# Experts run inside the block of the time mixing, their tiles fetched by GpSimd, the expert chosen on VectorE alone

## The chip, the cores and the metric

One Trainium2 chip; the kernel runs on one core of it. The metric is the time of one execution on the device in microseconds. TensorE does the matmuls, VectorE and ScalarE the element-wise work, GpSimd some element-wise work and transfers, SyncE nothing but transfers in this kernel. Each engine has a program of its own and runs it in order; semaphores tie the programs together.

## The reference

Two layers over 16 sequences of 256 tokens with 128 features, fp32. Each sublayer's output is added to its input and layer-normalised. Layer 0 is a time mixing (RWKV: a recurrence over the tokens, then a channel mixing), and then a mixture of 8 experts in which each token goes to one. Layer 1 is a linear attention and a soft mixture of experts with 512 slots. What the change touches is the mixture of layer 0:

```python
logits = jnp.einsum('bsd,de->bse', x, router_w) + router_b
probs = jax.nn.softmax(logits, axis=-1)
top1 = jnp.argmax(probs, axis=-1)
out = jnp.zeros_like(x)
for i in range(E):
    h = jnp.einsum('bsd,df->bsf', x, w1[i]) + b1[i]
    a, g = jnp.split(h, 2, axis=-1)
    y = jnp.einsum('bsh,hd->bsd', a * jax.nn.sigmoid(g), w2[i]) + b2[i]
    out = out + jnp.where((top1 == i)[..., None], y, 0.0)
```

## The kernel before

The kernel has three blocks of programs, one after the other, with a boundary at which all engines meet.

**Block 1: time mixing and routing.** Two sequences make a turn; there are 8 turns. Four parts of different turns run in one step of a pipeline (`pipeline`): N (first normalisation, turn s + 2), M (time mixing, s + 1), C (channel mixing, s) and R (routing, s - 1). The last two steps have only the parts C and R, and only R. In R, TensorE makes the logits (L485). VectorE takes their maximum (L812) and marks the candidates, the experts whose logit reaches it (L816). GpSimd multiplies the marks by a preference (L665), VectorE takes the largest (L822), the first best, and marks the chosen expert (L826). TensorE counts with a triangle of ones how many tokens before this one chose the same expert (`ranks`, L438 and L442), and VectorE adds the counts of the turns before (`places`, L834). GpSimd picks each token's own place (L691, L696), turns it into a row number (L702) and scatters the four tiles of the turn to `sorted_x` in HBM, each expert having a region of its own there (L711, four indirect transfers). GpSimd also makes the scale of each normalisation (`to_rstd`, L648 to L653), for N, C and M. After the last turn VectorE works out the tables: which expert (`tile_expert`) and which row of `sorted_x` (`tile_row`) each of 40 tiles has. SyncE writes zeros behind each expert's tokens (L395, 8 stores).

**Block 2: experts.** Two tiles of 128 tokens make a step, 20 steps, 39 tiles in use. A step's parts are T (transpose the tiles of step s + 2, L1099, and copy them on ScalarE, L1127), F (16 matmuls by w1 for each tile of step s + 1, L1092; sigmoid on ScalarE, L1121; product on VectorE, L1151) and S (8 matmuls by w2, L1082; addition on VectorE, L1143; store). SyncE asks for everything in this order in each step:

```python
row = row_of(s + 2, u)
settle(sp, xg_turned[u], s + 3, sp_passed)
sp.dma_start(xg[u][:, :], sorted_x[bass.ds(row, P), :]).then_inc(xg_loaded[u], 16)
...
settle(sp, lin_ready[u], s + 1, sp_passed)
load_w1(s + 2, h, u)
...
sp.wait_ge(y_rows_ready[u], s + 2)
sp.dma_start(sorted_y[bass.ds((s * U + u) * P, P), :], y_rows[u][:, :]).then_inc(y_stored[u], 16)
```

each of the three for both tiles (u = 0, 1) before the next (L1041, L1058, L1050). `row_of` and `load_w1` read a register from a table. There is one `xg` buffer for each u, and two of w1 for each u (even and odd steps); w1 is asked for by the expert of the tile, 512 KB each. VectorE waits before each addition until the store of the step before has landed.

**Block 3: layer 1.** It is not changed.

Of the kernel before, what the change touches and what calls it, by code (L numbers as in the profile page):

```python
# [73 lines left out]
def two_layer_kernel(nc, x_in, vecs_in, rows_in, consts_in, w, out):  # L74
# [26 lines left out]
    with ctx:  # L101
# [51 lines left out]
        tile_row = sb("tile_row", [P, XTILES], I32)  # L153
# [102 lines left out]
        preferred = sb("preferred", [P, TURN_TILES, E], scope=rw)  # L256
        first_best = sb("first_best", [P, TURN_TILES], scope=rw)
# [4 lines left out]
        slot_now = sb("slot_now", [P, TURN_TILES], I32, scope=rw)  # L262
        stage = bufs("stage", [P, NT, D])
# [18 lines left out]
        candidates_ready = sem("candidates_ready", rwkv_sems)  # L282
        preferred_ready = sem("preferred_ready", rwkv_sems)
# [32 lines left out]
        def pipeline(eng, step):  # L316
# [11 lines left out]
            for s in range(TURNS - 2, TURNS + 1):  # L328
                step(live(s), *place(s))

        with nc.Block() as block:

            @block.sync
            def _(sp):
# [57 lines left out]
                sp.wait_ge(end_rows_ready, 1)  # L392
                for e in range(E):
                    row = sp.value_load(end_row[0:1, e:e + 1], min_val=0, max_val=E * REGION - P)
                    sp.dma_start(sorted_x[bass.ds(row, P), :], zeros[:, :]).then_inc(zeroed_sem, 16)  # L395

            @block.tensor
            def _(pe):
# [10 lines left out]
                def step(parts, n, m, c, r):  # L409
# [101 lines left out]
                    if "R" in parts:  # L511
                        ranks()
                    if "M" in parts:
                        time_mixing_out(1)
# [4 lines left out]
                last.then_inc(slot_turned, 1)  # L519

            @block.scalar
            def _(act):
# [96 lines left out]
                pipeline(act, step)  # L619
                act.wait_ge(slot_turned, 1)  # L620
                act.activation(slot_cols[:, :], bank(0, 1), ACT.Copy)

            @block.gpsimd
            def _(pool):
# [31 lines left out]
                def step(parts, n, m, c, r):  # L656
                    p1 = Chain(pool, pool_rwkv[1], n, 3 * U)
                    p2 = Chain(pool, pool_rwkv[2], m, 3 * U)
                    p3 = Chain(pool, pool_rwkv[3], c, 3 * U)
                    if "N" in parts:  # L660
                        for u in range(U):
                            to_rstd(p1, 1, EPS_TM, n, u)
                    if "R" in parts:
# [24 lines left out]
                    if "R" in parts:  # L688
                        q = Chain(pool, pool_place, r, 6)
                        pool.wait_ge(places_ready, r + 1)  # L690
                        q.step(pool.tensor_tensor(own_place[:, :, :], place[:, 0:TURN_TILES, :],  # L691
                                                  chosen[:, 0:TURN_TILES, :], ALU.mult))
                        half = E // 2
                        while half:
                            q.wait()
                            q.step(pool.tensor_tensor(own_place[:, :, 0:half], own_place[:, :, 0:half],  # L696
                                                      own_place[:, :, half:2 * half], ALU.add))
                            half //= 2
                        q.wait()
                        if follows(r):  # L700
                            settle(pool, scattered, r * 16 * TURN_TILES, pool_passed)
                        pool.tensor_copy(slot_now[:, :], own_place[:, :, 0]).then_inc(slots_ready, 1)  # L702
                        q.step(pool.tensor_copy(place_f[:, bass.ds(r * TURN_TILES, TURN_TILES)], own_place[:, :, 0]))
                        q.step(pool.tensor_copy(first_of[:, bass.ds(r * TURN_TILES, TURN_TILES)], first_best[:, :]))
                        q.close()
                        settle(pool, slots_ready, r + 1, pool_passed)
                        for u in range(U):
                            settle(pool, stage_ready[u], r * 16 + 32, pool_passed)
                            for j in range(NT):
                                t = u * NT + j  # L710
                                pool.indirect_dma_start(sorted_x,  # L711
                                                        bass.IndirectOffsetOnAxis(ap=slot_now[:, t:t + 1], axis=0),
                                                        stage[u][:, j, :], None).then_inc(scattered, 16)

                pipeline(pool, step)

            @block.vector
            def _(dve):
# [101 lines left out]
                def first_candidate(q, r):  # L820
                    dve.wait_ge(preferred_ready, r + 1)
                    q.step(dve.tensor_reduce(first_best[:, :], preferred[:, :, :], AX, ALU.max))  # L822
# [145 lines left out]

        rw.close()
        layer0.close()  # L970

# [835 lines left out]
```

## Time and profile before

| | us |
|---|---|
| median of three runs | 760.89 (759.53 to 762.59) |
| the profiled execution | 758.21 |
| its span, first to last instruction | 756.3 |
| TensorE busy in it | 657.2 (87%) |
| VectorE busy | 463.7 (61%) |
| ScalarE busy | 368.4 (49%) |
| GpSimd busy | 256.5 (34%) |

The busy shares are means over stages that differ. The rows further down name an engine (PE is TensorE, PEld its weight load, DVE VectorE, ACT ScalarE, POOL GpSimd, SPq the queue of SyncE), a line of the program, an operation and its tiles. Times of rows are from the start of the span.

### The profile page before, as it was taken

Reading aid. Unit: us, or ns where it says so; the run is one execution under the profiler, and the core shown is the slowest. Engines: PE = TensorE matmul, PEld = TensorE weight load, DVE = VectorE, ACT = ScalarE, POOL = GpSimd, SP = SyncE. Lnnn points to the kernel's source line nnn. Section 1 sums busy time; section 2 is a strip of 40 time slices with the busy share of each in tenths; the row PEclk is TensorE's granted clock in tenths of the full one; section 3 lists DMA queues with packets and bytes.
Section 4 is the critical chain, followed back from the end, with each engine's and each line's share of the span. In section 5 each row is a group of like instructions: output and inputs, shape, how many; then the busy total and the mean of one; then the engine's idle time right before and its main releaser. Section 6 shows DMA issues by size and latency. Waiting matters only on the chain. (4 is left out here: it accounts for less than half of the span.)

```text
span 756.3 us, 14708 instructions
## 1 busy us (share of the span) xinstructions
PE 657.2 (87%) x4043; PEld 523.5 (69%) x4044; DVE 463.7 (61%) x1378; ACT 368.4 (49%) x818; POOL 256.5 (34%) x555
## 2 busy tenths in 40 slices
PE   4599989989670589889878899999999999999995
PEld 3488778878560588888864467777777777777773
DVE  5888788887532244434424667777777767777632
ACT  4478777778440234433411255454554444455442
POOL 3333856576545000000014433333443333343200
PEclk9699999989895699999999999999999999999999
DMA  4171111211112366666530000000000000000000
GB/s 136 37 216 54 59 49 40 64 55 41 34 38 69 134 198 184 182 201 201 174 118 17 8 8 15 15 14 14 8 13 10 10 14 14 14 15 8 8 8 14
DMA packets 44081, 47.51 MB, mean 63 GB/s; under 512 B 5200, under 2 KB 36240, under 8 KB 44048
## 3 DMA queue, kind: packets, MB, share of 16 engines
q1 hardware_dynamic: 42000, 42.91, 18.9%
q0 software_dynamic: 2048, 4.20, 1.9%
q8 instruction: 15, 0.25, 0.1%
q14 instruction: 18, 0.15, 0.1%
HBM read 35.10 MB, written 7.80 MB: 57 GB/s over the span
## 5 line engine op out<-in xcount | busy, mean ns | idle before, releaser
L1092 PE MATMUL banks<-xg_cols,w 128*128 128x128 f32 x624 | 80.8, 285 | 9.5 <-DMA w<-w_dram 8.8
L1092 PEld LDWEIGHTS banks<-xg_cols,w 128*128 128x128 f32 x624 | 75.8, 199 | 12.4 <-issue 11.8
L1121 ACT ACTIVATE gate<-banks,b_cols 128x128 f32<-128x128 f32 x156 | 44.6, 368 | 77.5 <-PE banks L1092 77.5
L1151 DVE SCALAR_TENSOR_TENSOR hidden<-banks,b_cols,gate 128x128 f32<-128x128 f32 x156 | 43.9, 344 | 38.8 <-ACT gate L1121 19.5
L1331 PE MATMUL banks<-ffn_w,act_cols 128*128 128x128 f32 x512 | 66.2, 278 | 0.7 <-ACT act_cols L1477 0.7
L1331 PEld LDWEIGHTS banks<-ffn_w,act_cols 128*128 128x128 f32 x512 | 60.7, 192 | 8.4 <-issue 6.8
L1325 PE MATMUL banks<-slots_cols,ffn_w 128*128 128x512 f32 x128 | 64.1, 606 | 0.8 <-ACT slots_cols L1492 0.8
L1525 POOL MEMSET v_rows<- 128x2 f32 x2 | 0.2, 102 | 151.4 <-POOLq L1025 151.4
L1477 ACT ACTIVATE act_cols<-banks 128x512 f32<-128x512 f32 x64 | 38.2, 597 | 26.9 <-PE banks L1325 26.8
L1082 PE MATMUL banks<-w,hidden 128*128 x312 | 43.2, 282 | 6.5 <-DVE hidden L1151 3.8
L1082 PEld LDWEIGHTS banks<-w,hidden 128*128 128x128 f32 x312 | 38.2, 193 | 10.1 <-issue 9.9
L401 PE MATMUL banks<-consts,normed 128*128 128x128 f32 x96 | 19.2, 314 | 28.7 <-ACT normed L533 28.6
L1143 DVE TENSOR_TENSOR y_rows<-banks,b_rows 128x128 f32<-128x128 f32 x39 | 11.4, 291 | 50.7 <-DMA sorted_y<-y_rows 41.8
L1543 POOL TENSOR_TENSOR rstd_b<-mean_var_b,eps 128x2 f32<-128x2 f32 x16 | 3.1, 196 | 114.8 <-DVE mean_var_b L1612 114.8
L406 PE MATMUL banks<-h_cols,cm_Wk_now 128*128 128x256 f32 x128 | 39.5, 391 | 0.0
L407 PE MATMUL banks<-h_cols,cm_Wk_before 128*128 128x256 f32 x128 | 38.9, 386 | 0.0
L648 POOL TENSOR_TENSOR rstd<-mean_var,eps 128x2 f32<-128x2 f32 x48 | 12.1, 251 | 77.2 <-DVE mean_var L748 77.1
L711 POOL DMA_INDIRECT sorted_x<-stage,slot_now x32 | 33.0, 1031 | 13.7 <-issue 13.7
L651 POOL TENSOR_TENSOR rstd<-rstd,neg_half 128x2 f32<-128x2 f32 x48 | 35.5, 739 | 4.0
L401 PEld LDWEIGHTS banks<-consts,normed 128*128 128x128 f32 x96 | 12.4, 158 | 34.4 <-ACT normed L533 26.2
L1532 POOL DMA_INDIRECT y_got<-sorted_y,y_idx x32 | 32.4, 1011 | 9.3 <-issue 7.5
L1516 ACT ACTIVATE combine<-banks 128x1024 f32<-128x1024 f32 x16 | 16.4, 1024 | 39.2 <-PE banks L1448 39.2
(235 smaller groups left out, 1652.4 us busy)
## 6 DMA issues: line engine op xcount, KB each, us to landing
w<-w_dram SPq DMA_DIRECT2D x40, 512.0 KB, 4.3
xg<-sorted_x SPq DMA_DIRECT2D x40, 64.0 KB, 1.9
sorted_y<-y_rows SPq DMA_DIRECT2D x39, 64.0 KB, 4.0
x_in_rows<-x_dram SPq DMA_DIRECT2D x16, 128.0 KB, 2.2
x_res<-x_dram SPq DMA_DIRECT2D x16, 128.0 KB, 2.4
xa<-normed SPq DMA_DIRECT2D x16, 128.0 KB, 2.2
stage<-normed SPq DMA_DIRECT2D x16, 128.0 KB, 2.1
out_dram<-final SPq DMA_DIRECT2D x16, 128.0 KB, 1.8
```

Of the source, the lines that this page charges most:

```text
L406: pe.matmul(dst, now[:, lo:hi], h[:, 1:T + 1], start=True, stop=False)
L407: return pe.matmul(dst, before[:, lo:hi], h[:, 0:T], start=False, stop=True)
L651: p.step(pool.tensor_tensor(rstd[u][:, :], rstd[u][:, :], neg_half[:, 0:NT], ALU.pow))
L711: pool.indirect_dma_start(sorted_x, bass.IndirectOffsetOnAxis(ap=slot_now[:, t:t + 1], axis=0), stage[u][:, j, :], None).then_inc(scattere ...
L1082: last = pe.matmul(dst, hidden[u][:, c, :], w2[:, bass.ds(e2, 1), c, :].squeeze(1), start=(c == 0), stop=(c == XC - 1))
L1092: last = pe.matmul(bank(u, k, c * P, (c + 1) * P), w1[parity][u][:, lo:lo + P], xg_cols[u][:, :], start=True, stop=True)
L1121: act.activation(gate[u][:, c, :], bank(u, 2, c * P, (c + 1) * P), ACT.Sigmoid, bias=b1_cols[:, bass.ds(e1 * GC + XC + c, 1)]).then_inc(ga ...
L1151: last = dve.scalar_tensor_tensor(hidden[u][:, c, :], bank(u, 1, c * P, (c + 1) * P), b1_cols[:, bass.ds(e1 * GC + c, 1)], gate[u][:, c, : ...
L1325: pe.matmul(banks[:, 6 + c % 2, :], ffn_w1[:, c * P:(c + 1) * P], slots_cols[ub][:, :], start=True, stop=True).then_inc(S["hid_ready"][ub], 1)
L1331: last = pe.matmul(banks[:, 6, s * D:(s + 1) * D], act_cols[ub][:, c, s * P:(s + 1) * P], ffn_w2[:, c, :], start=(c == 0), stop=(c == HC - 1))
L1477: act.activation(act_cols[ub][:, c, :], banks[:, 6 + c % 2, :], ACT.Gelu).then_inc(S["gelu_ready"][ub], 1)
L1532: pool.indirect_dma_start(y_got[u][:, j, :], None, sorted_y, bass.IndirectOffsetOnAxis(ap=y_idx[u][:, j:j + 1], axis=0)).then_inc(S["y_gat ...
```

## The change

Block 2 goes away as a block. Each engine's program of the experts (`experts_sync`, `experts_tensor`, `experts_scalar`, `experts_vector`, `experts_gpsimd`) follows its program of the time mixing directly, and a semaphore `tables_ready` stands in the place of the boundary. The tiles `xg` are fetched by GpSimd. SyncE keeps stores and w1; for each u the store comes first, and then w1 of step s + 3, as soon as the matmuls of step s + 1 have left its buffer. Half of the zero stores go to ScalarE's queue. The product of candidates and preferences moves from GpSimd to VectorE, in the place of its own input. In the last step but one GpSimd searches places and scatters ahead of the scales, and TensorE ranks ahead of the last channel matmuls; in the last step VectorE searches the places. The clearing of the first block's semaphores moves to the end of GpSimd's program of the experts.

```diff
+        def zero_behind(eng, experts):
+            eng.wait_ge(end_rows_ready, 1)
+            for e in experts:
+                row = eng.value_load(end_row[0:1, e:e + 1], min_val=0, max_val=E * REGION - P)
+                eng.dma_start(sorted_x[bass.ds(row, P), :], zeros[:, :]).then_inc(zeroed_sem, 16)
+
+        def experts_sync(sp):
+            def step(parts, s, h):
+                for u in range(U):
+                    if "S" in parts and u < pairs_of(parts, "S"):
+                        sp.wait_ge(y_rows_ready[u], s + 2)
+                        sp.dma_start(sorted_y[bass.ds((s * U + u) * P, P), :], y_rows[u][:, :]
+                                     ).then_inc(y_stored[u], 16)
+                    if "W" in parts and not (isinstance(s, int) and (s + 3) * U + u >= USED_TILES):
+                        settle(sp, lin_ready[u], s + 2, sp_passed)
+                        load_w1(s + 3, (h + 1) % 2, u)
...
+            sp.wait_ge(tables_ready, 1)
+            for turn in range(2):
+                for u in range(U):
+                    load_w1(turn, turn, u)
+            step("W", -1, 1)
...
+        def experts_gpsimd(pool):
+            def step(parts, i, h):
+                s = i * 2 + h
+                if "T" in parts:
+                    for u in range(U):
+                        settle(pool, xg_turned[u], s + 3, pool_passed)
+                        row = pool.value_load(tile_rows[0:1, bass.ds((s + 2) * U + u, 1)],
+                                              min_val=0, max_val=SORTED_ROWS - P)
+                        pool.dma_start(xg[u][:, :], sorted_x[bass.ds(row, P), :]).then_inc(xg_loaded[u], 16)
+
+            pool.wait_ge(tables_ready, 2)
+            pool.wait_ge(scattered, 16 * TILES)
+            pool.wait_ge(zeroed_sem, 16 + 16 * E)
+            expert_pipeline(pool, step)
+            pool.wait_ge(y_rows_ready[0], 2)
+            numbers = [made.num for made in used_semaphores]
+            assert numbers == list(range(numbers[0], numbers[0] + len(numbers)))
+            pool.sem_clear(range(numbers[0], numbers[-1] + 1))
...
-                sp.wait_ge(end_rows_ready, 1)
-                for e in range(E):
-                    row = sp.value_load(end_row[0:1, e:e + 1], min_val=0, max_val=E * REGION - P)
-                    sp.dma_start(sorted_x[bass.ds(row, P), :], zeros[:, :]).then_inc(zeroed_sem, 16)
+                zero_behind(sp, range(E // 2))
+                experts_sync(sp)
...
                     if "M" in parts:
                         time_mixing_out(0)
+                    elif "R" in parts:
+                        ranks()
...
+                zero_behind(act, range(E // 2, E))
                 act.wait_ge(slot_turned, 1)
                 act.activation(slot_cols[:, :], bank(0, 1), ACT.Copy)
+                experts_scalar(act)
...
-                    if "R" in parts:
-                        pool.wait_ge(candidates_ready, r + 1)
-                        pool.tensor_tensor(preferred[:, :, :], candidate[:, :, :],
-                                           preference.unsqueeze(1).to_broadcast([P, TURN_TILES, E]), ALU.mult
-                                           ).then_inc(preferred_ready, 1)
...
+                    if "R" in parts and "M" not in parts:
+                        if "C" in parts:
+                            find_places()
+                        scatter()
...
+                def preferences(q):
+                    q.wait(4)
+                    q.step(dve.tensor_tensor(candidate[:, :, :], candidate[:, :, :],
+                                             preference.unsqueeze(1).to_broadcast(wide), ALU.mult))
...
+                def choice(q, r):
+                    q.wait(6)
+                    if follows(r):
+                        dve.wait_ge(pool_place, (r - 1) * PLACE_STEPS + 1)
...
+                def own_places(q):
+                    dve.wait_ge(places_ready, TURNS)
+                    dve.wait_ge(pool_place, (TURNS - 1) * PLACE_STEPS)
+                    q.wait(q.step(dve.tensor_tensor(own_place[:, :, :], place[:, 0:TURN_TILES, :],
+                                                    chosen[:, 0:TURN_TILES, :], ALU.mult)))
+                    q.wait(q.step(dve.tensor_reduce(last_place[:, :], own_place[:, :, :], AX, ALU.add)))
+                    dve.wait_ge(scattered, 16 * TURN_TILES * (TURNS - 1))
+                    dve.tensor_copy(slot_now[:, :], last_place[:, :]).then_inc(slots_ready, 1)
+                    dve.tensor_copy(place_f[:, TILES - TURN_TILES:TILES], last_place[:, :])
```

## Rows read from the trace of the kernel before

**Rows 1.** Busy time by stage, us (instructions), granted clock, DMA share, GB/s

```profile
core 0: us, PE busy (x) PEld busy (x) DVE busy (x) ACT busy (x) POOL busy (x), PEclk, DMA share, GB/s
66.69:89.73 23.04, 21.65 (x139) 19.07 (x138) 20.25 (x56) 18.58 (x46) 12.99 (x30) 1.00 0.15 44
89.73:114.22 24.49, 21.86 (x130) 18.86 (x129) 20.44 (x56) 18.15 (x44) 15.90 (x39) 0.93 0.17 54
...
233.25:255.28 22.03, 1.94 (x7) 1.08 (x7) 5.55 (x19) 1.24 (x4) 5.84 (x11) 0.50 0.46 149
260.72:383.46 122.74, 109.80 (x903) 103.73 (x902) 50.73 (x180) 47.22 (x182) 0.00 (x0) 0.99 0.62 185
383.46:392.60 9.14, 5.38 (x44) 4.79 (x41) 3.58 (x13) 2.00 (x9) 0.00 (x0) 0.98 0.36 116
```

**Rows 2.** Who waited for whom over the span: us, times, longest

```profile
DVE y_rows L1143 <- DMA sorted_y<-y_rows: 41.8, 18, 3.7
...
DVE first_best L822 <- POOL preferred L665: 11.2, 6, 5.5
```

**Rows 3.** The same view, from 40 to 200 us alone

```profile
DVE first_best L822 <- POOL preferred L665: 5.3, 4, 1.4
```

**Rows 4.** Timeline of the change-over: start, us, engine, line, [idle before]

```profile
215.78 3.94 PE L501 MATMUL banks<-cm_wv,k_sq 128*128 128x128 f32 x32
...
219.86 0.20 POOL L648 TENSOR_TENSOR rstd<-mean_var,eps 128x2 f32<-128x2 f32 x1 [8.26 <-DVE mean_var L748]
...
224.82 0.25 POOL L691 TENSOR_TENSOR own_place<-place,chosen 128x32 f32<-128x32 f32 x1
...
226.75 0.19 DVE L816 TENSOR_TENSOR candidate<-logits,best 128x32 f32<-128x32 f32 x1
...
231.17 0.95 POOL L711 DMA_INDIRECT sorted_x<-stage,slot_now  x1 [0.30 <-issue]
232.14 0.27 POOL L665 TENSOR_TENSOR preferred<-candidate,consts 128x32 f32<-128x32 f32 x1
...
233.25 0.20 DVE L834 TENSOR_TENSOR place<-banks,place 128x40 f32<-128x40 f32 x1 [0.40 <-PE banks L442]
...
236.05 8.05 SPq L395 DMA_DIRECT2D sorted_x<-zeros  x8
...
240.41 0.97 POOL L711 DMA_INDIRECT sorted_x<-stage,slot_now  x1 [0.30 <-issue]
...
245.25 3.68 SPq L1058 DMA_DIRECT2D w<-w_dram  x4
...
254.29 0.69 PE L1099 MATMUL banks<-consts,xg 128*128 128x128 f32 x2 [9.41 <-DMA xg<-sorted_x]
```

**Rows 5.** Timeline of SyncE's queue: one step of the experts, and the next

```profile
289.59 1.67 SPq L1041 DMA_DIRECT2D xg<-sorted_x  x2
292.36 1.58 SPq L1058 DMA_DIRECT2D w<-w_dram  x2
294.15 0.91 SPq L1050 DMA_DIRECT2D sorted_y<-y_rows  x2
296.06 1.64 SPq L1041 DMA_DIRECT2D xg<-sorted_x  x2
```

**Rows 6.** Timeline of TensorE in the experts, where nothing waits

```profile
290.18 1.06 PE L1082 MATMUL banks<-w,hidden 128*128 x8
...
291.07 1.95 PE L1092 MATMUL banks<-xg_cols,w 128*128 128x128 f32 x16
...
292.86 0.38 PE L1099 MATMUL banks<-consts,xg 128*128 128x128 f32 x2
```

**Rows 7.** Transfers: engine, count, KB each, median us from issue to landing

```profile
w<-w_dram SPq DMA_DIRECT2D x40, 512.0 KB, 4.3
...
sorted_y<-y_rows SPq DMA_DIRECT2D x39, 64.0 KB, 4.0
```

**Rows 8.** GpSimd's scatters: ns min/median/max, and us to landing

```profile
L711 POOL DMA_INDIRECT sorted_x<-stage,slot_now x32: 954/966/1213, 84.8 to 240.4; - x32
...
DMA to landing us min/median/max: 2.2/2.3/3.6
```

More of the change, by code:

```diff
@@ L329, in pipeline, with bufs @@
                 step(live(s), *place(s))
+        ex = ExitStack()
+        def bufs(name, shape, dt=F32, scope=ex):
+            return [sb(f"{name}{u}", shape, dt, scope) for u in range(U)]
+        w1 = [bufs(f"w1_{parity}", [P, GLU]) for parity in range(2)]
+        xg = bufs("xg", [P, D])
+        xg_cols = bufs("xg_cols", [P, P])
+        gate = bufs("gate", [P, XC, P])
+        hidden = bufs("hidden", [P, XC, P])
+        y_rows = bufs("y_rows", [P, D])
+        tables_ready = sem("tables_ready", expert_sems)
@@ new lines, in two_layer_kernel, with expert_pipeline, live @@
+        gate_ready = pair("gate_ready", expert_sems)
+        hidden_ready = pair("hidden_ready", expert_sems)
+        down_ready = pair("down_ready", expert_sems)
+        y_rows_ready = pair("y_rows_ready", expert_sems)
+        STEPS = XTILES // U
+        USED_TILES = TILES + E - 1
+        def expert_pipeline(eng, step):
+            def live(s):
+                return "".join(part for part, k in (("T", 2), ("F", 1), ("S", 0)) if 0 <= s + k < STEPS)
+            for s in (-2, -1):
+                step(live(s), s // 2, s % 2)
+            with eng.Fori(0, (STEPS - 2) // 2) as i:
+                step("TFS", i, 0)
+                step("TFS", i, 1)
+            for s in (STEPS - 2, STEPS - 1):
+                step(live(s), s // 2, s % 2)
@@ new lines, in experts_gpsimd, with step @@
+        def experts_gpsimd(pool):
+            def step(parts, i, h):
+                s = i * 2 + h
+                if "T" in parts:
+                    for u in range(U):
+                        settle(pool, xg_turned[u], s + 3, pool_passed)
[10 more added lines that the diff above has]
+            pool.sem_clear(range(numbers[0], numbers[-1] + 1))
@@ L659, in step, with find_places, scatter @@
                     p3 = Chain(pool, pool_rwkv[3], c, 3 * U)
+                    def find_places():
+                        q = Chain(pool, pool_place, r, PLACE_STEPS)
+                        pool.wait_ge(places_ready, r + 1)
+                        if follows(r):
+                            settle(pool, pool_place, r * PLACE_STEPS, pool_passed)
+                        q.step(pool.tensor_tensor(own_place[:, :, :], place[:, 0:TURN_TILES, :],
+                                                  chosen[:, 0:TURN_TILES, :], ALU.mult))
+                        half = E // 2
+                        while half:
+                            q.wait()
+                            q.step(pool.tensor_tensor(own_place[:, :, 0:half], own_place[:, :, 0:half],
+                                                      own_place[:, :, half:2 * half], ALU.add))
+                            half //= 2
+                        q.wait()
+                        if follows(r):
+                            settle(pool, scattered, r * 16 * TURN_TILES, pool_passed)
+                        pool.tensor_copy(slot_now[:, :], own_place[:, :, 0]).then_inc(slots_ready, 1)
+                        q.step(pool.tensor_copy(place_f[:, turn_tiles], own_place[:, :, 0]))
+                        q.close()
+                    def scatter():
+                        settle(pool, slots_ready, r + 1, pool_passed)
+                        for u in range(U):
+                            settle(pool, stage_ready[u], r * 16 + 32, pool_passed)
+                            for j in range(NT):
+                                t = u * NT + j
+                                pool.indirect_dma_start(sorted_x,
+                                                        bass.IndirectOffsetOnAxis(ap=slot_now[:, t:t + 1], axis=0),
+                                                        stage[u][:, j, :], None).then_inc(scattered, 16)
                     if "N" in parts:
@@ L687, in step @@
                                            ).then_inc(slot_rms_ready, 1)
[L688 to L713, printed above, removed]
+                    if "R" in parts and "M" in parts:
+                        find_places()
+                        scatter()
                 pipeline(pool, step)
+                experts_gpsimd(pool)
             @block.vector
@@ L914, in step @@
                         candidates(qr)
+                        preferences(qr)
                         first_candidate(qr, r)
-                        choice(qr)
-                    if qr:
+                        choice(qr, r)
+                        places(r)
+                    if parts == "R":
+                        own_places(qr)
+                    elif qr:
                         qr.close()
@@ L969, in two_layer_kernel @@
+                experts_vector(dve)
+        ex.close()
         rw.close()
         layer0.close()
[L975 to L985 removed]
```

330 lines of the change are left out of this document (136 added, 194 removed).

## Prediction

> **What bounds the kernel now.** I read the busy time by stage first [rows 1]. They give two turns of the time mixing (two sequences each), the change-over to the experts, and the experts' loop with its end. In a turn TensorE is busy for 21.6 of 23.0 us, in the next for 21.9 of 24.5, VectorE for some 20: two engines near their limit, in one order. In the change-over TensorE works 1.9 of 22.0 us at the low clock (granted 0.50): nothing there is bound by arithmetic, it is a chain of waits. In the experts' loop TensorE has 109.8 of 122.7 us, GpSimd nothing at all.
>
> Then the waits [rows 2]: VectorE waits 11.2 us in six places for GpSimd's product of candidates and preferences, and 41.8 us for the stores of the experts' results to land. Four of the six, 5.3 us, lie in the turns between 40 and 200 us, up to 1.4 each [rows 3]; the longest, 5.5, at the change-over. The first turn of [rows 1] had none and took 23.04 us; the next four had one each and took 98.33 together, from 89.73 to 188.06, the first of them 24.49. So the wait is on the path: it goes straight into the turn.
>
> The timeline of the change-over [rows 4] shows the chain: the last candidates are there at 226.94, GpSimd is in four scatters until 232.12 and multiplies only then; places at 233.25, last scatter issued at 240.41, eight zero stores on SyncE from 236.05 to 244.10, a block boundary, four w1 loads, and only then the tiles; first transpose at 254.29.
>
> Last, the loop of the experts. SyncE issues six transfers a step in fixed order [rows 5]: two tiles 1.67, two w1 1.58, two stores 0.91 us, with some 2.3 us of gaps, 6.47 us from one step's tiles to the next. The step itself takes 122.74 / 18 = 6.82 us [rows 1] (18 steps from the transpose of one to the same of the last). TensorE alone would need less: in [rows 6], where nothing waits, 8 matmuls of w2 take 0.89 us, 16 of w1 1.79, two transposes 0.25, so a step is 2 x (0.89 + 1.79) + 0.25 = 5.61 us. So SyncE's issue order holds the step, not TensorE.
>
> **The change part by part.**
>
> *Choice of the expert.* GpSimd's product becomes one more VectorE instruction of 0.19 us (the same form as the one at 226.75), about 0.11 when it runs behind another; six turns: 0.7 us more. What goes is the wait, 5.3 us in four turns [rows 3]. Gain 5.3 - 0.7 = 4.6. Bounds: 0, if TensorE (busy 94%) takes up the slack, and 98.33 - 4 x 23.04 = 6.2, if every turn becomes like the first [rows 1]. I take 4.6, since the first turn ran at 23.04 with all its TensorE work. The added wait for GpSimd's reading of the previous turn's choice costs nothing: GpSimd reads it at the end of the preceding step, and this covers it; if the scatter were half a turn late, all of VectorE would queue behind it. The copy of the first choice (0.18 us on GpSimd) goes and nothing waits for it.
>
> *Last two turns.* The ranks of turn 6 go ahead of the 32 matmuls that begin at 215.78 [rows 4]; five small matmuls, at 0.11 each as in [rows 6] 0.6 us at most. Their places are then there at about 216.2; search and scatter take the 7.3 us that they took before (from 224.82 to 232.12), so until 223.5. The statistics of the last turn, which GpSimd began at 219.86, queue behind them, 3.6 us late; GpSimd then runs its two sets without a gap, and I take 3.1 for what reaches the last candidates: 226.9 becomes 230.0. From there three VectorE instructions (0.22 apart) and the ranks: places at 231.3 instead of 233.25. Gain here 2.0. The search moves from GpSimd to VectorE: three short instructions, 0.7 us, ahead of the table; so the table gains 1.2 only, and the last scatter is issued at about 237.0 instead of 240.41, landed 2.3 later [rows 8], 239.3.
>
> *Zero stores and block boundary.* SyncE issues eight in 8.05 us [rows 4]. Half go to ScalarE's queue, both from about 234.2, done at 238.5, landed before 240. ScalarE's slot copy and bias copy queue behind its four; they end near 239.6, when the first tile is not yet there, which hides them; without that cover they would cost their 0.9 us. SyncE then asks for w1 from 239 (four in 3.7 us, as at 245.25), the first landing 4.3 later [rows 7], 243.3.
>
> *First tiles.* GpSimd waits for scatters and zeros (240), looks up the row, issues: I take 0.7 for the look-up (a w1 issue with one costs 1.58 / 2, a store without one 0.91 / 2, and the pairs differ by 0.67 [rows 5]) and 3.0 to landing. First transpose near 243.9 against 254.29: gain 10.4 for the whole change-over, the 2.0 above among it. Bounds: 2, if only the places move and the rest follows as before, and 12, if the tile comes 3.0 us after the last scatter.
>
> *The loop.* SyncE keeps two stores and two w1 loads: 0.91 + 1.58 and gaps, under 4 of the 6.5 us. A w1 buffer is asked for as soon as its 16 matmuls end and used two steps later, over 10 us for a landing of 4.3 [rows 7]: it goes off the path. A store no longer stands behind tiles, so it is issued about 1.5 us into the step and has 5 us for its 4.0 [rows 7]. What is late next is the tile: one buffer for each of the two, free after its transpose, needed again 5.4 us later. GpSimd's loop is wake-up 0.4 (a transpose and a semaphore), look-up 0.7, issue 1.3 (0.97 [rows 8] and 0.30 idle, as at 231.17 [rows 4]), second look-up 0.7, landing 2.3 to 3.6 [rows 8]: 5.4 to 6.7 us. No row shows a plain transfer on GpSimd, so these indirect ones stand in. The step is between 5.6 (fetch hidden) and 6.7 (fetch sets it); the loop with a landing of 3.0 is 6.1, and only the second tile of a step is late, so I take 5.95. Gain 18 x (6.82 - 5.95) = 15.7; bounds 18 x 0.12 = 2.2 and 18 x 1.2 = 22.
>
> *End of the loop.* 9.14 us now [rows 1]. Without waits: transposes, 0.89 + 1.79 + 0.89, activations and product 1.3, 0.89, addition and store about 1.5, so 7.1. Gain 2.0; bounds 0 and 2.5. Clearing the semaphores moves to GpSimd's end, where GpSimd is idle: nothing. The second layer is the same code.
>
> Sum: 4.6 + 10.4 + 15.7 + 2.0 = 32.7 us off the profiled 758.2, so 725.5. The runs' median is 2.7 above the profiled execution: 728.
>
> **The rivals.**
>
> *A step that transfers set (about 744).* If the 6.82 us came from the traffic and not from SyncE's order, 17.0 us of the sum stay and 15.7 go: 760.9 - 17.0 = 744. For it: stores land 4.0 us after issue behind w1, against 2.3 for a scatter [rows 7, 8]. Against it: the loop's transfers keep the DMA engines busy for 0.62 of the time [rows 1], and SyncE's issues fill 6.47 of the step. The Trainium skill (DMA: Bandwidth & Descriptors, Issuing engines are not separate DMA queues) says that transfers from different engines end on the same 16 DMA engines and that spreading them saves only the issue time, usually small beside the transfer. By that rule the step would stay and 744 be the time; here the issue time is not small, so I give it little.
>
> *A fetch that sets the step (about 742).* GpSimd's loop at its slow end, 6.7 us, every step: 760.9 - 17.0 - 2.2 = 742. For it: only one buffer a tile, and w1 always in flight now. Against it: that the longest landing of 32 was 3.6 [rows 8].
>
> *Slower than before.* The same fetch, but so long that it eats the other gains: 17.0 / 18 = 0.94, so from a step of 7.8 us on, 8.0 to be measurably slower; the fetch would have to take 1.3 us more than its slow end. At a step of 8.6 it is 760.9 - 17.0 + 18 x 1.8 = 776. Its mechanism would be GpSimd held up by VectorE while it prepares a transfer. The rows bear little of it out: with VectorE over 80% busy the 32 scatters took 0.95 to 1.21 us [rows 1, 8]. The Trainium skill (SBUF — State Buffer, SBUF: two separate sides) warns of it: a transfer issued by GpSimd can starve while VectorE runs certain fast copies. By that rule the fetch would stall wherever VectorE copies in SBUF; the spread above shows 0.25 us at most.
>
> **How the numbers follow.** Forecast 0.70, traffic 0.12, slow fetch 0.14, slower 0.04. The bounds together would give 718 and 757; they hardly all fall on one side. From 717 to 746 the range holds the forecast and most of the next two. A change under 0.5% (3.8 us) is what a measurement here can't tell from none: faster 0.95, same 0.02, slower 0.03.
>
> **What would show it.** Right: turns of 23.1 us without VectorE waiting for GpSimd; the first transpose of the experts 28 us after the 32 matmuls that begin at 215.78, not 38.5; a step of 5.6 to 6.2 with TensorE waiting for tiles, not for w1, and VectorE hardly for stores. Wrong: a step over 6.5, with TensorE waiting for the tile's DMA (GpSimd) or for w1 (traffic); or turns still at 24.5, with another wait in the place of the old one.

## The result and the profile after

The changed kernel takes 735.89 us, the median of 4 runs (732.58 to 742.24), against 761.03 for the kernel before (759.53 to 762.59): the ratio is 0.9679, 95% interval 0.9626 to 0.9732. Forecast were 728 and a range of 717 to 746. The profiled run is the longest of the four, 742.24 us with a span of 740.5. A later run of the same kernel (below) gives a second profile: 733.91 us, the median of its five runs, span 732.2. Both are used; "first" and "second profile" mean these two. The line numbers are those of the changed kernel.

The stages, as in [rows 1], of the first profile: two turns, places to tiles, loop of the experts, its end, and two stretches of the second layer.

```profile
core 0: us, PE busy (x) PEld busy (x) DVE busy (x) ACT busy (x) POOL busy (x), PEclk, DMA share, GB/s
67.63:91.24 23.61, 21.64 (x129) 18.64 (x128) 20.42 (x58) 18.02 (x44) 11.75 (x28) 0.93 0.14 43
91.24:115.06 23.82, 22.97 (x150) 20.77 (x149) 20.55 (x57) 19.20 (x47) 15.69 (x37) 1.00 0.18 56
229.12:245.01 15.89, 1.66 (x7) 0.88 (x6) 6.00 (x23) 0.99 (x3) 5.13 (x6) 0.50 0.57 190
251.11:366.01 114.90, 105.26 (x902) 102.39 (x901) 51.08 (x180) 47.36 (x182) 19.59 (x36) 0.99 0.62 200
366.01:373.42 7.41, 5.37 (x44) 4.79 (x43) 3.13 (x11) 2.04 (x9) 0.04 (x2) 1.00 0.10 29
373.42:393.42 20.00, 16.65 (x44) 7.83 (x44) 4.93 (x20) 1.73 (x4) 8.42 (x16) 0.91 0.08 23
393.42:440.50 47.08, 41.57 (x196) 26.19 (x195) 29.50 (x87) 16.30 (x28) 17.10 (x28) 0.96 0.02 6
```

The same of the second profile: loop, end, and the second layer's first stretches.

```profile
249.35:361.37 112.02, 103.85 (x902) 100.79 (x901) 51.03 (x180) 47.25 (x182) 19.60 (x36) 1.00 0.62 205
361.37:368.60 7.23, 5.37 (x45) 4.79 (x43) 3.13 (x11) 2.03 (x9) 0.04 (x2) 1.00 0.10 29
368.60:388.60 20.00, 16.29 (x47) 7.50 (x48) 6.30 (x24) 1.95 (x5) 8.42 (x16) 1.00 0.08 23
388.60:435.68 47.08, 42.01 (x215) 27.54 (x214) 29.22 (x90) 17.40 (x30) 17.09 (x28) 1.00 0.02 6
```

Between marks that both kernels have, this is where the time came from (us; minus is gained):

| stage | forecast | first profile | second |
|---|---|---|---|
| start to the logits of turn 6 | -4.6 | -2.4 | -4.3 |
| those logits to the first expert transpose | -10.4 | -8.1 | -7.8 |
| first to second step's transpose | 0 | +1.0 | +0.8 |
| the loop, 18 steps | -15.7 | -7.8 | -10.7 |
| last transpose to the second layer's first matmul | -2.0 | -1.9 | -2.1 |
| second layer | 0 | +3.5 | +0.1 |
| sum | -32.7 | -15.8 | -24.1 |

The second layer is the same code. In the first profile its first 67 us have a granted clock of 0.91 and 0.96, in the second 1.00: that difference lies between two runs of one kernel, not in the change. What has to be explained is the loop and, smaller, the way to the first tile.

**The change-over.** Timeline of the first profile, as [rows 4].

```profile
213.47 3.82 PE L703 MATMUL banks<-cm_wv,k_sq 128*128 128x128 f32 x32
...
221.32 0.21 POOL L853 TENSOR_TENSOR rstd<-mean_var,eps 128x2 f32<-128x2 f32 x1
...
229.12 0.20 DVE L1054 TENSOR_TENSOR place<-banks,place 128x40 f32<-128x40 f32 x1 [0.40 <-PE banks L642]
...
231.06 3.72 ACTq L384 DMA_DIRECT2D sorted_x<-zeros  x4
231.12 3.71 SPq L384 DMA_DIRECT2D sorted_x<-zeros  x4
...
234.81 0.95 POOL L892 DMA_INDIRECT sorted_x<-stage,slot_now  x1 [0.30 <-issue]
...
235.71 3.76 SPq L399 DMA_DIRECT2D w<-w_dram  x4
...
238.67 0.59 POOL L522 DMA_DIRECT2D xg<-sorted_x  x1 [2.90 <-issue]
...
243.70 0.45 PE L443 MATMUL banks<-consts,xg 128*128 128x128 f32 x1 [13.37 <-DMA xg<-sorted_x]
```

The reader is to see the order w1, then tile: four loads of 512 KB are issued from 235.71, the first tile of 64 KB at 238.67, and it comes 5.0 us later. The second tile comes 1.3 us behind the first; TensorE waits for it too, 0.86 us, and that is most of what the third row of the table has lost.

**The loop.** Timeline of TensorE and GpSimd, one long and one short step of the first profile.

```profile
302.34 0.27 PE L443 MATMUL banks<-consts,xg 128*128 128x128 f32 x1
...
303.15 0.33 PE L443 MATMUL banks<-consts,xg 128*128 128x128 f32 x1 [0.54 <-DMA xg<-sorted_x]
...
304.00 0.54 POOL L522 DMA_DIRECT2D xg<-sorted_x  x1 [3.67 <-PE banks L443]
...
304.61 1.15 PE L426 MATMUL banks<-w,hidden 128*128 x8 [1.13 <-issue]
305.32 0.54 POOL L522 DMA_DIRECT2D xg<-sorted_x  x1 [0.77 <-issue]
...
310.06 0.38 PE L443 MATMUL banks<-consts,xg 128*128 128x128 f32 x2
...
310.28 1.06 PE L426 MATMUL banks<-w,hidden 128*128 x8
...
315.64 0.38 PE L443 MATMUL banks<-consts,xg 128*128 128x128 f32 x2
```

The steps alternate, here 7.72 and 5.58. In the long one TensorE waits 0.54 for the second tile, and then stands idle 1.13 more before the w2 matmuls, put down to "issue": to nothing that this view shows. Its waits from 251 to 352 us:

```profile
PE banks L426 <- issue: 7.0, 8, 1.2
PE banks L443 <- DMA xg<-sorted_x: 1.7, 3, 0.9
```

No engine waits there for w1, and VectorE's wait for the stores [rows 2] is gone. The unnamed idle is four times the named one, and it also stands in steps without a named wait (0.3 to 1.0 there). Theory A: the fetch into one buffer holds the loop, and the unnamed idle is its consequence. Theory B: the loop's return costs TensorE 1.0 to 1.3 us every second step, whatever the tiles do.

### The profile page after: what moved, and what is told of

The parts are those of the page before. It is cut to its first block and busy times, and to the rows that moved or that the text cites. A ratio compares the mean times of both kernels' runs of the same rounds, so it can differ in the third digit from the quotient of the medians.

```text
span 740.5 us, 14606 instructions
## 1 busy us (share of the span) xinstructions
PE 655.2 (88%) x4043; PEld 524.0 (71%) x4044; DVE 465.5 (63%) x1390; ACT 368.6 (50%) x818; POOL 271.7 (37%) x574
## 5 line engine op out<-in xcount | busy, mean ns | idle before, releaser
L463 ACT ACTIVATE gate<-banks,b_cols 128x128 f32<-128x128 f32 x156 | 44.5, 367 | 68.9 <-PE banks L436 68.9
L522 POOL DMA_DIRECT2D xg<-sorted_x x40 | 21.8, 546 | 106.4 <-issue 95.5
L853 POOL TENSOR_TENSOR rstd<-mean_var,eps 128x2 f32<-128x2 f32 x48 | 10.3, 215 | 76.5 <-DVE mean_var L961 76.4
L1492 PE MATMUL banks<-processed,combine 128*128 128x129 f32 x256 | 32.8, 281 | 0.8 <-DVE processed L1750 0.8
```

The source lines that it names most:

```text
L463: act.activation(gate[u][:, c, :], bank(u, 2, c * P, (c + 1) * P), ACT.Sigmoid, bias=b1_cols[:, bass.ds(e1 * GC + XC + c, 1)]).then_inc(ga ...
L1492: last = pe.matmul(banks[:, 7, j * N129:(j + 1) * N129], combine[ub][:, s, j * P:(j + 1) * P], processed[ub][:, s, :], start=(s == 0), sto ...
```

## The experiments

All ratios are to the kernel before, run beside them (757.8 to 760.4 us on the chips used).

**Tiles a step ahead.** Two buffers a tile, fetched a step earlier. (To make room for their semaphores, two others of the set-up, ahead of the loop, are shared.)

```diff
-xg = bufs("xg", [P, D])
+xg = [bufs(f"xg_{parity}", [P, D]) for parity in range(2)]
-settle(pool, xg_turned[u], s + 3, pool_passed)
+settle(pool, xg_turned[u], s + 2, pool_passed)      # not at the first step
-pool.dma_start(xg[u][:, :], ...
+pool.dma_start(xg[h][u][:, :], ...
```

> The changed kernel with each expert tile fetched one step earlier into one of two buffers by the step's parity. Theory A, that the expert loop is now held by a fetch that starts only when the one buffer is free and lands about 5.9 us later: with the fetch's start a whole step earlier its landing is covered, TensorE no longer waits for tiles, both halves of a pair of steps go to about 5.6 us, the eighteen loop steps from 114.9 us to 101 to 105 us, the whole about 10 to 14 us less than the changed kernel (723 to 726). Theory B, that TensorE loses 1.0 to 1.3 us at each return of its loop whatever the tiles do: only the few waits for tiles of 0.3 to 0.5 us go, the long half of the pair stays at 6.7 to 6.8, the loop takes 111 to 113 us, the whole 2 to 4 us less (732 to 734). Theory T, that the transfers' traffic sets the step: no change in the step, and w1 or the stores become the wait.

Measured: 724.35 us (723.50 to 725.88), ratio 0.9538 (0.9498 to 0.9578). All 18 steps take 5.58. The loop by stage:

```profile
251.24:351.64 100.40, 100.40 (x902) 100.40 (x901) 51.06 (x180) 47.03 (x182) 18.51 (x34) 1.00 0.73 228
```

TensorE is busy all the time, with the loop's returns unchanged: B falls, and so does the transfers' traffic as the bound (228 GB/s here, 185 before, [rows 1]).

```profile
L369 PEldq COMPARE_BRANCH  x1: 225/225/225, 303.2 to 303.2; - x1
L415 PEldq TENSOR_LOAD <-tile_expert x1: 309/309/309, 303.6 to 303.6; - x1
```

and with the tiles ahead (271 to 274 us), with the transposes and the w2 matmuls that follow:

```profile
L367 PEldq COMPARE_BRANCH  x1: 218/218/218, 271.9 to 271.9; - x1
L413 PEldq TENSOR_LOAD <-tile_expert x1: 316/316/316, 272.3 to 272.3; - x1
273.55 0.38 PE L441 MATMUL banks<-consts,xg 128*128 128x128 f32 x2
273.77 1.06 PE L424 MATMUL banks<-w,hidden 128*128 x8
```

With the tile ahead, branch and look-up are over before the transposes start, while older matmuls still run. With the late tile they start only when it has landed: the transpose begins at 303.15, the branch at 303.2, the look-up at 303.6, the w2 matmuls at 304.61. In every step of the loop in which TensorE stood idle ahead of those matmuls (first profile, the run with longer turns and the one with the look-ups first, both below) the look-up had begun 0.85 to 1.02 us before them; in the steps without idle, 1.1 to 1.9 (in one, 1.0).

**Longer turns.** Six steps in each turn of the loop on four engines, three turns for nine.

```diff
-with eng.Fori(0, (STEPS - 2) // 2) as i:
-    step("TFS", i, 0); step("TFS", i, 1)
+with eng.Fori(0, (STEPS - 2) // 6) as j:
+    for k in range(3):
+        step("TFS", j * 3 + k, 0); step("TFS", j * 3 + k, 1)
```

> The changed kernel with three pairs of steps written out in each turn of the expert loop on TensorE, ScalarE, VectorE and GpSimd, so three turns in place of nine; SyncE's loop is as it was. Theory A (one buffer, the tile's landing): the step after a return is long because the tile is late, so without returns the steps level out at the fetch's own 5.9 us, the loop stays within 2 us of 114.9 or gains little (105 to 113), with TensorE waiting for tiles in most steps. Theory B (TensorE pays 1.0 to 1.3 us at each return): six returns fewer give 6 to 8 us, the loop takes 107 to 109 us, and the long step is seen in every sixth step only, 6.7 to 6.8 us; the whole 728 to 730.

Measured: 735.12 (732.61 to 736.30), ratio 0.9671 (0.9627 to 0.9714): no gain. The loop is 112.13 us, the second profile's 112.02. The steps no longer alternate (six of 5.6, the others 5.8 to 7.5), but their mean is 6.23 (6.22 there), as A says. Timeline of TensorE in a step without a return before it:

```profile
269.41 0.70 PE L444 MATMUL banks<-consts,xg 128*128 128x128 f32 x2 [0.43 <-DMA xg<-sorted_x]
270.82 1.15 PE L427 MATMUL banks<-w,hidden 128*128 x8 [0.71 <-issue]
```

After a wait for a tile TensorE still loses 0.71 here (0.66 to 0.79 in three such steps), and 1.12 to 1.23 where a return stands behind the wait (five steps of the two profiles): the return is worth some 0.4 of it. With the tiles ahead it costs nothing.

**Both together.** The two edits above.

> The two before together: tiles a step ahead and three turns of six steps. If A and B both hold, the step is 5.6 us and only two or three steps of 6.7 remain: the loop takes 102 to 104 us, the whole 723 to 726. If A alone holds, it equals the run with the tiles ahead; if B alone, it equals the run with longer turns. If transfers set the step (theory T), the loop stays above 110 us.

Measured: 725.03 (723.15 to 726.53), ratio 0.9551 (0.9512 to 0.9590), loop 100.46: as with the tiles ahead alone.

**The look-ups first.** One buffer, but the rows of both tiles are looked up before GpSimd waits.

```diff
+rows = [pool.value_load(tile_rows[...(s + 2) * U + u...]) for u in range(U)]
 for u in range(U):
     settle(pool, xg_turned[u], s + 3, pool_passed)
-    row = pool.value_load(tile_rows[...])
-    pool.dma_start(xg[u][:, :], sorted_x[bass.ds(row, P), :])
+    pool.dma_start(xg[u][:, :], sorted_x[bass.ds(rows[u], P), :])
```

> The changed kernel, one buffer a tile as there, but GpSimd looks up both rows of a step before it waits for the buffers, so that only the issues and the landing stand between a transpose and the next tiles. If theory A holds (the fetch sets the step: in the trace after the change issue 1.65 us after the first transpose, the second 1.35 behind it, landing 3.0, 6.0 in all), this takes about 0.7 us off the first issue and 0.7 off the second, the fetch goes to some 4.6 to 5.2 us and hides in the step: steps of 5.6, the loop 100 to 104 us, the whole 723 to 727, the same as with a second buffer. If the late part is the transfer itself (or the look-ups cost less than I read), the loop stays at 108 us or more and the whole at 731 to 736.

Measured: 732.10 (729.16 to 732.76), ratio 0.9645 (0.9621 to 0.9668), between the two sides: loop 107.83, steps of 5.58 and of 6.2 to 6.7, nearly in turn. Timeline of two fetches, each with the transposes that use it and the w2 matmuls behind them, and the tiles' landing from 275 to 300 us:

```profile
276.91 1.22 POOL L522 DMA_DIRECT2D xg<-sorted_x  x2 [4.26 <-PE banks L443]
...
282.09 0.38 PE L443 MATMUL banks<-consts,xg 128*128 128x128 f32 x2
...
282.31 1.06 PE L426 MATMUL banks<-w,hidden 128*128 x8
...
283.16 1.23 POOL L522 DMA_DIRECT2D xg<-sorted_x  x2 [5.03 <-PE banks L443]
...
287.67 0.38 PE L443 MATMUL banks<-consts,xg 128*128 128x128 f32 x2
...
288.73 1.15 PE L426 MATMUL banks<-w,hidden 128*128 x8 [0.69 <-issue]
```

```profile
DMA to landing us min/median/max: 3.2/3.5/3.9
```

TensorE no longer waits for a tile in this stretch, yet it loses 0.33 to 0.7 in every second step. The first fetch shown has its second tile there at 280.8 (issued at 277.6, landed 3.2 later), 1.3 us before the transposes, and nothing is lost; the second at 287.1, 0.6 before, and 0.69 is lost. Of the twelve fetches from 252 to 323 us, five had landed at least 1.2 us before their transposes, and none was followed by idle; seven had landed later than 0.9 before them (one of them after), and all were, by 0.3 to 0.7. So a tile that lands just in time is still too late. In the run with tiles ahead they land longer (3.6) but some 5 us before their use, and nothing is lost.

**SyncE fetches the tiles**, as before the change, into one buffer:

```diff
 def step(parts, s, h):            # SyncE
+    for u in range(U):
+        row = sp.value_load(tile_rows[...])
+        settle(sp, xg_turned[u], s + 3, sp_passed)
+        sp.dma_start(xg[u][:, :], sorted_x[bass.ds(row, P), :])
```

> The changed kernel, but SyncE fetches the expert tiles, two at the head of each step ahead of the stores and w1 loads, into the same single buffers; GpSimd fetches none. If SyncE's order held the step before (the prediction's reason for giving tiles to GpSimd), the step returns to 6.6 to 7.0 us, TensorE waiting for tiles: the loop takes 119 to 126 us, the whole 4 to 11 us more than the changed kernel (740 to 747). If the loop's gain came from w1 being asked for earlier and the stores ahead of it, the step stays at 6.2 to 6.4 and the whole at 735 to 738. If GpSimd's fetch is itself the slow one (look-up, its own issue, landing), SyncE's is no longer and the step is 5.6 to 6.1: 724 to 733.

**SyncE fetches them a step ahead**, the same with two buffers:

> As the run with tiles a step ahead in two buffers, but SyncE issues them at the head of its step, GpSimd fetches none. Six issues a step on SyncE took 1.67 + 1.58 + 0.91 = 4.2 us and some 2.3 us of gaps before. If those gaps were waits for the tile's one buffer, they go, 4.2 us fit into a step of 5.6, and the loop takes 100 to 103 us, the whole 724 to 727: then it is the second buffer and not the engine that is worth the gain. If the order holds (each transfer waits for its turn behind a store that waits for VectorE), the step stays at 6.2 to 6.8 and the loop at 112 to 122 us, the whole at 736 to 746.

Measured: one buffer 745.48 (742.80 to 748.60), ratio 0.9832 (0.9800 to 0.9864), loop 118.27; two buffers 744.84 (741.11 to 749.10), ratio 0.9793 (0.9760 to 0.9827), loop 121.85. My estimate that six issues fit into 5.6 us was wrong. SyncE's queue in the second of these runs:

```profile
275.56 1.58 SPq L391 DMA_DIRECT2D xg<-sorted_x  x2
277.37 0.35 SPq L399 DMA_DIRECT2D sorted_y<-y_rows  x1
278.67 0.34 SPq L407 DMA_DIRECT2D w<-w_dram  x1
279.21 0.35 SPq L399 DMA_DIRECT2D sorted_y<-y_rows  x1
280.50 0.34 SPq L407 DMA_DIRECT2D w<-w_dram  x1
282.25 1.60 SPq L391 DMA_DIRECT2D xg<-sorted_x  x2
```

and all that it waited for in the loop's 121.85 us:

```profile
SPq L399 <- DVE y_rows L497: 5.7, 6, 2.4
SPq L71 <- PE banks L448: 2.2, 3, 1.0
```

From one step's tiles to the next are 6.69 us, with hardly a wait: a w1 load comes 1.3 after the store in front, the next step's tiles 1.75 after the last load. These gaps are SyncE's own work; the loop without the waits listed is 6.3 us a step, over TensorE's 5.58. On SyncE the second buffer is worth nothing that these runs can tell (the two intervals overlap; the two loops don't compare, since the profiled runs are the fastest of the one kernel and the slowest of the other), on GpSimd 11 us: the step of 5.58 takes both.

**w1 asked for as late as before** (tiles ahead on GpSimd):

```diff
-settle(sp, lin_ready[u], s + 2, sp_passed); load_w1(s + 3, (h + 1) % 2, u)   # behind the store
+settle(sp, lin_ready[u], s + 1, sp_passed); load_w1(s + 2, h, u)             # ahead of both stores
```

> As the run with tiles a step ahead (GpSimd), but SyncE asks for w1 as before the change, two steps ahead at the head of its step and ahead of the stores, not as soon as the buffer is free. w1 lands 3.4 to 4.3 us after its issue; asked for at the head of a step of 5.6 us and used at the head of the next, it is there in time if nothing stands in front of it: no change, loop 100 to 102 us, the whole 724 to 726. If the earlier request is needed, TensorE waits for w1 in most steps, the step goes to 6 us and more, the whole to 731 and more.

Measured: 723.76 (723.47 to 726.61), ratio 0.9531 (0.9504 to 0.9558), loop 101.16. The stores are late again (VectorE waits 16.0 us for them from 251 to 352 us), at no cost. The earlier request is not what the loop gained by.

**w1 held behind the first tiles**, in the changed kernel and with the tiles ahead:

```diff
 for turn in range(2):
+    if turn:
+        for u in range(U):
+            sp.wait_ge(xg_loaded[u], 16)
     for u in range(U):
         load_w1(turn, turn, u)
```

> The changed kernel, in which SyncE's loads of w1 for the second pair of tiles wait until the first two tiles have landed. Theory C, that the first tiles landed 5 us after their issue because w1's loads of 1 MB in all were in front of them on the same DMA engines: the tiles land after about 3 us, the first transpose comes about 28 us after the last projection's first matmul in place of 30.2, 2 us less in all (734), if w1 of the second pair isn't late for it. Rival: the first landing is slow for another reason (the first reads of rows that have just been written): the first transpose stays at 30 us, no change or up to 1 us more.

> Tiles a step ahead in two buffers and w1 for the second pair held until the first tiles have landed. Theory C (w1's loads in front of the first tiles on the DMA engines): the first transpose 28 to 28.5 us after the last projection's 32 matmuls begin in place of 30.2 to 30.6, the first step not over 6.4, the whole about 2 us under the run with tiles ahead alone (722). If w1 of the second pair comes too late for its step, the first step grows by what was gained and the whole stays at 724.

Measured: in the changed kernel 738.83 (735.69 to 741.96), ratio 0.9740 (0.9695 to 0.9784); with the tiles ahead 721.04 (719.30 to 721.75), ratio 0.9513 (0.9498 to 0.9528). In both the first transpose comes 28.4 us after the 32 matmuls' start, 2 us sooner than the 30.2 and 30.6 of the same kernels without the hold, and the step after it takes 6.4 us, as in the kernel before, in place of 7.2 to 7.4. The landing of the first step's two tiles: with nothing held (first profile, 230 to 244 us), held (the changed kernel, 230 to 242.5 us), and in the kernel before (249 to 251 us), where SyncE asked for them 4.6 us behind the first of the same four loads:

```profile
DMA to landing us min/median/max: 4.9/5.0/5.0
```

```profile
DMA to landing us min/median/max: 2.1/2.6/3.1
```

```profile
DMA to landing us min/median/max: 3.4/3.9/4.4
```

The loads in front are what makes the first tiles late. In the times nothing is seen of it in the changed kernel, whose median is even higher: its loop took 115.05 us (114.90 and 112.02 without the hold). With the tiles ahead the loop stays at 100.4 and the ratio falls by 0.0025, some 2 us, but the intervals of the two ratios overlap.

**All zero stores on SyncE** (tiles ahead; ScalarE issues none).

```diff
-zero_behind(sp, range(E // 2))
+zero_behind(sp, range(E))
-zero_behind(act, range(E // 2, E))
```

> Tiles a step ahead, and one part of the change undone: SyncE issues all eight zero stores, ScalarE none. In the trace after the change four issues take 3.71 us on either queue, from 231.1 to 234.8, and the last scatter is issued at 234.81. With all on SyncE they end at about 238.5, w1 is asked for from 239.4 in place of 235.7, and the tiles, which wait for the zeros to land, are issued 1.5 to 2.5 us later than at 238.7. By the prediction's working the first transpose is 2 to 4 us later and the whole 726 to 729. Rival: w1, later now, is no longer in front of the first tiles, they land in 3 us in place of 5, and the two cancel: the first transpose is later by less than 1 us, the whole 724 to 725, but w1 becomes what the first step waits for.

Measured: 727.52 (725.35 to 728.52), ratio 0.9587 (0.9568 to 0.9607). The first transpose comes 33.6 us after the 32 matmuls in place of 30.6: the split is worth 3.0 us of the 2 to 4 expected. The intervals of the two ratios overlap by a little.

**The choice alone**, in the kernel before.

```diff
-pool.tensor_tensor(preferred[:, :, :], candidate[:, :, :], preference..., ALU.mult)
+q.step(dve.tensor_tensor(preferred[:, :, :], candidate[:, :, :], preference..., ALU.mult))
```

> The kernel before with one part of the change: the product of candidates and preferences on VectorE, no round trip to GpSimd; the experts' block, its transfers and the order of the last two turns as before. By the prediction's term the turns give 4.6 us (bounds 0 to 6.2); beside it the last product no longer waits for GpSimd's four scatters until 232.12, so places come some 4 us earlier and the table with them, of which 2 to 4 us reach the first expert tile: 6.5 to 8.5 us in all (752 to 754). Rival, from the profile after the change, in which alternate turns still take 23.8 us: most of the wait was slack that TensorE, busy 94%, needs anyway; then 2.5 to 3.5 us in the turns and 2 to 4 behind them, 755 to 757. A third case: nothing in the turns, the whole not under 758.

Measured: 754.76 (753.38 to 758.49), ratio 0.9947 (0.9927 to 0.9966), 4.0 us. The four turns that had the wait take 93.87 us (98.33 before), the first, which had none, 23.60 (23.04). Behind the turns nothing is gained: from the logits of turn 6 to the first transpose are 44.5 us, 44.1 before. The 2 to 4 us that I expected there did not come. The trace shows what holds them: the places of the last turn are there 5.2 us sooner, but its scatters start 26.3 us after those logits, as before. GpSimd waits for their rows, which SyncE sends only at 230.00, when the scatters of turn 6, the last of them issued at 227.76, have landed. The new order of the last two turns moves those scatters; no run has it alone.

**The changed kernel again.**

> The changed kernel again, unchanged, for a median on the same chip as these runs and a second profile: 735 to 737 by the first four runs. Theory A says that a loop held by a fetch, each tile by its own landing, varies from run to run and from step to step (first four runs 732.6 to 742.2) where the kernels with tiles ahead agree within 2.4 to 3.4 us; the same spread should be seen again, with loop times of 107 to 115 us in the second profile, and the second layer 363 to 365 us where the first profile has 367.1.

Measured: 733.91 (733.41 to 735.50), ratio 0.9686 (0.9670 to 0.9703). Loop and second layer are as expected, the median is a little under the 735 to 737; the spread of the first four runs did not come back.

## Why the prediction was right, and where not

*Choice of the expert.* Right in place and size: the four turns gave 4.4 us where 4.6 stood (4.7 in the second profile), and VectorE waits no more for GpSimd. The turn before them grew by 0.6, so not quite all reaches the end; what came before it differs by 1.6 us between the two profiles. The turns alternate between 23.8 and 23.2 us; the 23.1 given as a sign would have been more than the 4.6.

*Change-over.* Counted from the start of the 32 matmuls, the working put the places at 15.5 us, the last scatter at 21.2, w1 at 23.2 and the first transpose at 28.1; the first profile has 15.7, 21.3, 22.2 and 30.2. The statistics behind GpSimd's scatters moved as said (3.8 us late, 3.6 forecast), and the zero stores' split is worth 3 us. The term that was mis-sized is the first tile's landing: 3.0, taken from the scatters, was 5.0, because w1, which the working too asks for first, is in front of it. Held back, the transpose comes at 28.4. The kernel before had a nearer row: its own first tiles, behind the same loads, took 3.4 and 4.4.

*Loop.* The fetch as a whole was costed well, in part by luck: 6.1 us forecast; in the trace 1.66 to the first issue (1.1 forecast), 1.32 to the second (2.0) and 3.0 to landing, 6.0. That SyncE's order had held the step is shown by the two runs that give the tiles back to it. The step that failed is the one after: "only the second tile of a step is late, so I take 5.95". A step was taken to lie between 5.6, fetch hidden, and the fetch's own length. The runs showed 6.22 to 6.38, because TensorE pays for a late tile beyond its lateness: 0.7 us more before the next w2 matmuls, 1.1 to 1.2 with a loop's return, and 0.3 to 1.0 where the tile came just in time. The cause stands in the sequencer's rows: the branch and the look-up of w2's expert begin only when the tile has landed, and the w2 matmuls begin 0.85 to 1.02 us after the look-up and some 1.4 after the branch. The Trainium skill (Perfetto Trace Analysis, Sequencer Loop) says that an engine's sequencer reads instructions one by one, pushes those for the engine into a queue and does control work itself. The trace agrees: with the tile ahead the look-up begins 1.5 to 1.9 us before the w2 matmuls, under matmuls that were queued before, and nothing is lost.

*End of the loop, second layer.* 2.0 forecast, 1.9 and 2.1 measured to the second layer's first matmul; nothing in the second layer by the second profile. The end's terms add up to 7.3 us without the transposes, not 7.1, and 7.41 and 7.23 were measured.

*The rivals.* Traffic does not set the step: with the same transfers it takes 5.58 us at 228 GB/s. The rule of the Trainium skill that stood beside it (DMA: Bandwidth & Descriptors, Issuing engines are not separate DMA queues) is borne out in that spreading saves issue time; that this is small is not so here, where SyncE's six issues took 6.3 to 6.7 us against a step of 5.58. The fetch that sets the step was the nearest to what happened, at 6.2 to 6.4 us instead of 6.7. GpSimd held up by VectorE did not show: its 36 tile issues in the loop took 544 to 547 ns each.

Against the forecast of 728 the median is 8 us late. In the second profile 24.1 of 32.7 us came: 5.0 are missing in the loop, 0.8 in the step ahead of it and 2.6 in the change-over (the 0.8 and 2 of the 2.6 are w1 in front of the tiles), 0.3 before that.

## What to carry to other kernels

When a transfer is made the last thing to arrive, don't price the step at the larger of work and transfer: ask how far ahead of its use it lands, and give it a second buffer, since a wait on the busy engine cost more than its length here: what the engine's sequencer has to do behind the wait, look-ups and loop returns, is no longer hidden. Moving a transfer to an idle engine and starting it a step earlier were worth 11 us each here, and the second nothing that could be seen without the first. Where a small transfer that starts a stage is issued next to large ones that are needed later, put it in front: the best kernel here (tiles ahead, w1 held) runs at 0.9513 of the time before, 13 us under the changed kernel beside it.

## What the runs showed of the hardware

- A w1 load on SyncE, with a semaphore and a look-up ahead of it, came 1.3 us after the issue before it, though the issue itself lasts 0.34. GpSimd's look-up between two tile issues of 0.54 costs some 0.65: mostly 0.77 to 0.85 between them with it, 0.14 with the look-ups first.
- On TensorE a matmul whose operand is looked up began 0.85 to 1.02 us after the look-up's start wherever the engine had run dry (the look-up itself lasts 0.3 to 0.4), and 1.36 to 1.46 after the loop's branch where one stood ahead of it.
- A tile of 64 KB on GpSimd's queue lands in 2.0 to 3.1 us while the second pair's w1 is held back, 2.9 to 3.6 (medians) amid the loop's transfers, and 4.9 to 5.4 behind four w1 loads issued from 3 us before.
- In the first profile a stop for a tile was followed by a lower clock: 0.87 us of wait and 1.17 of idle, and then 16 w1 matmuls took 3.35 us for 1.95, granted clock 0.66 from 290 to 295 us, a mean of its two levels, and 1.00 on either side. It does not always follow: 0.54 of wait and 1.13 of idle from 302.34 us on left the next 16 at 1.95. Where tiles come ahead, the loop's clock stays at 1.00.
